# Order of the second attention's first queries, maxima and context 3 on one NeuronCore

## The chip, the core and the metric

The kernel runs on one core of a Trainium2 chip. Its engines work side by side and meet at semaphores: TensorE (PE) multiplies matrices and transposes, VectorE (DVE) and ScalarE (ACT) read its results out of the eight PSUM banks, GpSimd (POOL) computes between on-chip buffers, and SyncE (SP) mostly issues transfers (DMA); ACT issues some too. Each engine takes its instructions strictly in the order in which the program lists them, so an instruction that waits holds back everything behind it on the same engine.

The metric is the device time of one execution in microseconds (us), lower being better. Three executions of the kernel before took 1768.25, 1769.01 and 1778.95 us.

## What is computed

A block of a transformer with two layers: `x` is 16 sequences of 100 tokens with 512 features, and each attention looks at a context of 16 x 361 rows. Layer 0 has a linear attention and a mixture of experts; layer 1 has a softmax attention and a second mixture of experts. Cut to the part that the change touches:

```python
def _L1_xattn_ref(query, key, value, mask, Wq, Wk, Wv, Wo):
    Q = (query @ Wq).reshape(b, q_len, 4, 4, 32)      # 16 query heads in 4 groups
    K = (key @ Wk).reshape(b, kv_len, 4, 32)          # one key head per group
    V = (value @ Wv).reshape(b, kv_len, 4, 32)
    scores = jnp.einsum('bqghd,bkgd->bghqk', Q / math.sqrt(32), K)
    scores = scores + slopes * (key position - query position)
    w = jax.nn.softmax(jnp.where(mask, scores, neg), axis=-1)
    return jnp.einsum('bghqk,bkgd->bqghd', w, V).reshape(b, q_len, 512) @ Wo
x = x + tanh(g_ffn[0]) * _L0_ffn_ref(layernorm(x), ...)
x = x + tanh(g_xattn[1]) * _L1_xattn_ref(layernorm(x), ctx, ctx, ...)
```

## The kernel before

Matrices in float32 are split into a high and a low float16 half, and each product is three passes (high by high, high by low, low by high). With 4 chunks of 128 features that makes 12 matmuls for one result of 128 rows. `product` (line 1955) issues them; all carry line 1960 in the profile.

The second attention has a beginning and then 16 rounds, one for each sequence, here called batch. The beginning does three kinds of work:

* **Queries.** The 1600 tokens are cut into four chunks of 400. For each chunk `c`, PE does four query products `m` (128 query features each). ACT copies the high half out of PSUM (line 1170), DVE subtracts it for the low half (line 1861) and so frees the bank. The four products use banks 0, 1, 2 and again 0. When a chunk is done, ACT issues 4 transfers (line 1175) and SP 8 (line 706) that lay the rows out in `Q1`.
* **Keys and values** of batches 0, 1 and 2. `context1(b)` on ACT (line 993) makes the high half of the context, POOL the low half (line 858), and SP can load the next context over the same buffer only when POOL is done (line 700). PE does `keys1(b)`, ACT and DVE read it out (lines 1151, 1855), SP stores and reloads it (lines 711 to 717); PE does `values1(b)` and ACT reads it out (line 1158). Keys and values of batch 2 share bank 3, so `values1(2)` waits until DVE has read the keys.
* **Maxima.** The softmax needs a bound for each row ahead of the exponents. `largest(b, i)` is one pair of heads: two matmuls on PE (line 2332), one reduction on DVE (line 1868). The pairs take turns in two pairs of PSUM banks, so pair `n` waits for the reduction of pair `n - 2`. When 8 pairs are reduced, DVE scales them (`bounded`, line 1872), PE transposes them (`maxima`, line 2340), ACT and DVE split them (lines 1182, 1876), and SP writes them into `Q1` with 2 transfers (line 722).

After that comes the first round. It opens with `scores(0, 0)` on PE (line 2371), which waits for those 2 transfers and for the last query products to leave banks 1, 2 and 0. ACT's exponents follow (line 1194).

Nothing plans this order at run time: it is written out by hand for each engine. SP's own list around the place is `keys1(2)`, `context1(4)`, `queries1(2)`, `maxima(0)`, `queries1(3)`. Its `context1(4)` begins with `sp.wait_ge(ctx_split, b + B)`, which is the end of POOL's split of context 3.

Of the kernel before, what the change touches and what calls it, by code (L numbers as in the profile page):

```python
# [29 lines left out]
KC = D // P  # L30
# [5 lines left out]
NCH = 4  # L36
# [70 lines left out]


AHEAD = 5
RING = [("m", 0, i) for i in range(NPAIR)] + [("t", 0, 0)] + [("m", 1, i) for i in range(AHEAD)]  # L110
for _b in range(B):
    _next, _later, _last = ([_b + n] if 0 <= _b + n < B else [] for n in (1, 2, -1))
# [71 lines left out]
def build(nc, a, out, stop=4):  # L184
    with ExitStack() as ctx:
# [365 lines left out]
        def ring_bank(kind, b, i=0):  # L551

            return 4 + 2 * (RING_AT[kind, b, i] % 2)
# [325 lines left out]
        def _(act):  # L879
# [109 lines left out]
            def context1(b):  # L989
                act.wait_ge(ctx_loaded, 16 * (b + B + 1))  # L990
                if b >= 2:
                    act.wait_ge(v_full, b - 1)
                nc.scalar.activation(ctx_p[b % 2][0], ctx_f, ACT.Copy).then_inc(ctx_hi, 1)  # L993
# [152 lines left out]
            if stop >= 3:  # L1146
                def keys1(b):
                    act.wait_ge(k_full, b + 1)
                    if b >= 2:
                        act.wait_ge(k_stored, 32 * (b - 1))  # L1150
                    nc.scalar.activation(kst[b % 2][:, 1, :], psum[:, (5, 5, 3)[min(b, 2)], 0:SK], ACT.Copy, scale=1.0 / WS).then_inc(k_hi, 1)

                def values1(b):
                    act.wait_ge(v_full, b + 1)
                    if b >= N_KEPT:
                        act.wait_ge(pv_full, 2 * (b - N_KEPT + 1))
                    for t, (t0, tn) in enumerate(KT):
                        ins = nc.scalar.activation(v1[b % N_KEPT][0:tn, t, :].rearrange("p (x c) -> p x c", x=2)[:, :, 0:4 * HD - HD]
                                                   .rearrange("p x (y c) -> p x y c", c=HD)[:, :, 0::2, :],
                                                   psum[0:tn, (6, 6, 3)[min(b, 2)], t * P:(t + 1) * P].rearrange("p (x y c) -> p x y c", x=2, y=2),  # L1160
                                                   ACT.Copy, scale=1.0 / WS)
                    ins.then_inc(v_ready, 1)

                def queries1(c):
                    pl = plan["q", 1]
                    for m in range(KC):
                        pl.written(act, f"q{m}", c)
                        if c >= 2 and m == 0:
                            act.wait_ge(q1_loaded[c % 2], 16 * 12 * (c // 2))
                        nc.scalar.activation(qst[c % 2][0][:, m, :], psum[:, pl.bank(f"q{m}"), 0:CW], ACT.Copy, scale=QS).then_inc(hi_done.sem, 1)  # L1170

                def queries1_rows(c):
                    act.wait_ge(hi_done.sem, hi["q", 1].at(c, KC - 1))
                    for r in range(4):
                        act.dma_start(Q1[KHI:KHI + HD, :, c * CW:(c + 1) * CW].rearrange("p (m r) t -> p m r t", r=4)[:, :, r, :],
                                      qst[c % 2][0][HD * r:HD * (r + 1)]).then_inc(q1_loaded[c % 2], 16)

                def maxima(b):
                    act.wait_ge(mT_full, b + 1)
                    if b >= 2:  # L1180
                        act.wait_ge(m_loaded[b % 2], 32 * (b // 2))
                    nc.scalar.activation(mrow[b % 2][0], psum[0:NH, ring_bank("t", b), 0:S], ACT.Copy).then_inc(m_hi, 1)
# [31 lines left out]
                values1(1)  # L1214
                queries1(1)
                queries1_rows(1)
                context1(3)
                keys1(2)
                values1(2)
                for c in range(2, NCH):  # L1220
                    queries1(c)
                    queries1_rows(c)
                maxima(0)
                for b in range(B):
                    exponents(b, 0)
                    if b:
# [21 lines left out]
        def _(dve):  # L1248
# [601 lines left out]
            if stop >= 3:  # L1850
# [7 lines left out]
                def queries1(c, m):  # L1858
                    pl = plan["q", 1]
                    dve.wait_ge(hi_done.sem, hi["q", 1].at(c, m))  # L1860
                    nc.vector.scalar_tensor_tensor(out=qst[c % 2][1][:, m, :], in0=psum[:, pl.bank(f"q{m}"), 0:CW], scalar=QS,
                                                   in1=qst[c % 2][0][:, m, :], op0=ALU.mult, op1=ALU.subtract).then_inc(pl.free_sem(f"q{m}"), 1)
                    pl.free_after(dve, f"q{m}", c)
                    nc.vector.engine_nop().then_inc(q1_low, 1)

                def largest(b, i):
                    dve.wait_ge(m_full, b * NPAIR + i + 1)
                    nc.vector.reduce_max(negm[b % 2][0:S, 2 * i:2 * i + 2], psum[0:S, ring_bank("m", b, i):ring_bank("m", b, i) + 2, 0:SK], AX_X, negate=True).then_inc(m_read, 1)  # L1868
# [5 lines left out]
                def maxima(b):  # L1874
                    dve.wait_ge(m_hi, b + 1)
                    nc.vector.tensor_tensor(mrow[b % 2][1], psum[0:NH, ring_bank("t", b), 0:S], mrow[b % 2][0], ALU.subtract).then_inc(m_low, 1)
# [32 lines left out]
                for m in range(KC):  # L1909
                    queries1(1, m)  # L1910
                keys1(2)
                for c in range(2, NCH):
                    for m in range(KC):
                        queries1(c, m)
                        largest(0, (c - 2) * KC + m)
                bounded(0)
                maxima(0)
                for i in range(AHEAD):
                    largest(1, i)
                for b in range(B):  # L1920
                    after, later = b + 1 < B, b + 2 < B
                    if after:
# [31 lines left out]
        def _(pe):  # L1954
# [327 lines left out]
            def values1(b):  # L2282
                bank = (6, 6, 3)[min(b, 2)]
                if b == 0:
                    plan["blk", 0, NBLK[0] - 1].free_after(pe, "d10")
                elif b == 1:
                    pe.wait_ge(v_ready, 1)
                else:
                    pe.wait_ge(k_low, b + 1)
                for t, (t0, tn) in enumerate(KT):  # L2290
                    product(psum[0:tn, bank, t * P:(t + 1) * P], lambda h, k: ctx_p[b % 2][h][:, k, t0:t0 + tn], lambda h, k: wk1[h][:, k, P:2 * P],
                            v_full if t == 2 else None)
# [8 lines left out]
            if stop >= 3:  # L2301
# [34 lines left out]
                def maxima(b):  # L2336

                    ring("t", b)
                    pe.wait_ge(max_ready, b + 1)
                    nc.tensor.transpose(psum[0:NH, ring_bank("t", b), 0:S], negc[b % 2][0:S, :], ident[0:S, 0:S]).then_inc(mT_full, 1)  # L2340
# [52 lines left out]
                values1(1)  # L2393
                queries1(1)
                keys1(2)
                values1(2)
                for c in range(2, NCH):
                    queries1(c, lambda m: largest(0, (c - 2) * KC + m))
                maxima(0)
                for i in range(AHEAD):  # L2400
                    largest(1, i)
                for b in range(B):
                    after, later = b + 1 < B, b + 2 < B
                    scores(b, 0)
# [121 lines left out]
```

## Time and profile before

| what | value |
|---|---|
| median of three executions | 1769.01 us |
| their range | 1768.25 to 1778.95 us |
| the profiled execution, its own time | 1778.28 us |
| its span, first to last instruction | 1776.4 us |
| TensorE busy, share of the span | 1654.0 us, 93% |
| VectorE, ScalarE, GpSimd busy | 1069.8, 715.9, 314.9 us |
| mean granted TensorE clock | 0.974 of full speed |

The profiled execution was itself 9.3 us slower than the median. The 2 us between its span and its time lie around the first and last instruction. The stretch that the change reorders runs from about 1062 to 1101 us of the span. In a timeline row the first number is the start in us from the span's start, the second the time from the start to the end of all instructions merged into it; an idle time stands in brackets with what ended it. The granted clock is 1.00 at full speed (2.4 GHz) and 0.50 at the lower level (1.2 GHz).

### The profile page before, as it was taken

How to read it: one execution, taken by the hardware profiler on the slowest of the kernel's cores; microseconds unless marked ns; L12 is line 12 of the kernel's file. 1: busy time of each engine (PE TensorE's matmuls, PEld its weight loads, DVE VectorE, ACT ScalarE, POOL GpSimd, SP SyncE). 2: the span in 40 equal slices, each digit the busy share in tenths (PEclk: the TensorE clock that was granted, in tenths of full speed). 3: DMA queues.
4: the chain of work that ended last, by engine and by line, in shares of the span. 5: the costliest groups of instructions: out<-in, count | busy, mean ns of one | idle time of the engine just before them, and what ended most of it. 6: DMA issues, size and time to landing. Idle time of an engine off the chain costs nothing.

```text
span 1776.4 us, 34600 instructions
## 1 busy us (share of the span) xinstructions
PE 1654.0 (93%) x13867; PEld 1061.6 (60%) x13867; DVE 1069.8 (60%) x1902; ACT 715.9 (40%) x1126; POOL 314.9 (18%) x330
## 2 busy tenths in 40 slices
PE   1979999999799999999999987999988899999999
PEld 0446666666555577876455554555543565787764
DVE  4745555555466587774563644666653667777755
ACT  2331222222143277774222342555541433777631
POOL 0010111111050212112130111111100502212154
PEclk9999999999899999999999997999997999999999
DMA  5011111111122288975222034333201123888734
GB/s 211 1 34 35 35 35 35 35 35 34 42 90 101 97 285 319 318 247 155 77 84 76 18 90 120 90 91 88 75 15 62 67 102 125 313 318 303 251 109 144
DMA packets 86652, 211.48 MB, mean 119 GB/s; under 512 B 17913, under 2 KB 42041, under 8 KB 85497
## 3 DMA queue, kind: packets, MB, share of 16 engines
q1 hardware_dynamic: 62800, 159.73, 27.0%
q0 software_dynamic: 9280, 30.42, 5.5%
q10 hardware_dynamic: 14448, 19.55, 3.1%
q8 instruction: 93, 1.52, 0.4%
q14 instruction: 31, 0.25, 0.0%
HBM read 173.05 MB, written 31.99 MB: 115 GB/s over the span
## 4 chain that ended last, share of the span: by engine, by line
PE 86%; DVE 6%; ACT 3%; issue 2%; ACTq 1%; DMA 1%; SPq 0%; POOL 0%; DVEq 0%
PE psum L1960 55%; PE psum L2197 7%; PE psum L2242 6%; PE psum L2387 4%; PE psum L2083 3%; PE psum L2332 2%; PE psum L2068 2%; PE psum L2371 2%; DVE work L1868 2%; PE psum L2216 1%; PE psum L2094 1%; ACTq L921 1%; PE psum L1973 1%; DVE work L1700 1%; DMA work<-in_ctxT 1%
## 5 line engine op out<-in xcount | busy, mean ns | idle before, releaser
L1960 PE MATMUL psum<-big,work 128*128 128x256 f16 (+3 forms) x2880 | 259.6, 251 | 7.6 <-DVE big L1780 7.4
L1960 PEld LDWEIGHTS psum<-big,work 128*128 128x128 f16 (+1 forms) x2880 | 240.5, 106 | 33.8 <-issue 10.4
L1960 PE MATMUL psum<-nT_hi,work 128*128 128x400 f16 (+1 forms) x1088 | 212.4, 338 | 0.3 <-issue 0.3
L1960 PE MATMUL psum<-wproj,work 128*128 128x512 f16 (+3 forms) x1152 | 163.7, 302 | 5.6 <-DVE wproj L1855 5.6
L1960 PE MATMUL psum<-work,wproj 128*128 128x361 f16 x960 | 159.6, 322 | 6.8 <-issue 5.3
L1960 PEld LDWEIGHTS psum<-nT_hi,work 128*128 128x128 f16 (+1 forms) x1088 | 110.4, 102 | 78.0 <-issue 6.2
L2197 PE MATMUL psum<-work,big 128*128 128x512 f16 (+3 forms) x663 | 149.3, 384 | 5.2 <-DVE x L1747 4.5
L1868 DVE TENSOR_REDUCE work<-psum 100x2 f32<-100x722 f32 x128 | 112.8, 903 | 46.9 <-PE psum L2332 45.7
L1960 PEld LDWEIGHTS psum<-wproj,work 128*128 128x128 f16 (+1 forms) x1152 | 96.7, 110 | 66.9 <-DVE wproj L1855 6.0
L1960 PEld LDWEIGHTS psum<-work,wproj 128*128 128x128 f16 x960 | 93.3, 99 | 65.6 <-issue 7.2
L2242 PE MATMUL psum<-work,big 128*128 128x512 f16 (+1 forms) x576 | 130.9, 379 | 0.0
L1774 DVE SCALAR_TENSOR_TENSOR work<-wproj,work 128x1408 f16<-128x1408 f32 (+1 forms) x60 | 99.8, 1666 | 32.8 <-ACT work L1063 32.8
L1960 PE MATMUL psum<-nT_lo,work 128*128 128x400 f16 (+1 forms) x544 | 116.7, 338 | 0.0
L2197 PEld LDWEIGHTS psum<-work,big 128*128 128x128 f16 (+3 forms) x663 | 65.1, 99 | 84.7 <-issue 12.4
L822 POOL TENSOR_TENSOR work<-work 128x1444 f16<-128x1444 f32 x16 | 46.8, 2926 | 358.5 <-ACT work L960 358.5
L1774 DVE SCALAR_TENSOR_TENSOR work<-work 128x1408 f16<-128x1408 f32 (+1 forms) x60 | 98.4, 1661 | 9.3 <-ACT work L1063 9.3
L2242 PEld LDWEIGHTS psum<-work,big 128*128 128x128 f16 (+1 forms) x576 | 56.2, 98 | 59.2 <-DVE big L1789 0.3
L1063 ACT ACTIVATE work<-wproj 128x1408 f16<-128x1408 f32 (+1 forms) x60 | 84.1, 1405 | 14.4 <-ACT big L1123 14.4
L1045 ACT ACTIVATE big<-psum 128x400 f32<-128x400 f32 x44 | 22.1, 503 | 163.5 <-PE psum L1960 163.5
L1063 ACT ACTIVATE work<-work 128x1408 f16<-128x1408 f32 (+1 forms) x60 | 83.9, 1399 | 2.1 <-ACT big L1123 2.1
L1747 DVE SCALAR_TENSOR_TENSOR x<-psum,shared,x 128x512 f32<-128x512 f32 (+1 forms) x78 | 57.5, 747 | 44.6 <-PE psum L2197 44.4
L858 POOL TENSOR_TENSOR work<-work 128x1444 f16<-128x1444 f32 x16 | 46.8, 2923 | 211.2 <-ACT work L993 211.2
(222 smaller groups left out, 2590.7 us busy)
## 6 DMA issues: line engine op xcount, KB each, us to landing
wproj<-in_w_expert SPq DMA_DIRECT2D x40, 704.0 KB, 6.0
work<-in_w_expert SPq DMA_DIRECT2D x40, 704.0 KB, 5.7
work<-in_ctxT SPq DMA_DIRECT2D x32, 722.0 KB, 4.5
wproj<-in_w_expert SPq DMA_DIRECT2D x20, 768.0 KB, 5.6
work<-in_w_expert SPq DMA_DIRECT2D x20, 768.0 KB, 7.0
ys_d<-big ACTq DMA_DIRECT2D x24, 512.0 KB, 6.8
xn_d<-norm SPq DMA_DIRECT2D x26, 256.0 KB, 2.0
big<-in_w_attn SPq DMA_DIRECT2D x6, 1024.0 KB, 13.0
```

What stands on the lines that cost most here:

```text
L822: nc.gpsimd.tensor_tensor(ctx_p[b % 2][1], ctx_f, ctx_p[b % 2][0], ALU.subtract).then_inc(ctx_split, 1)
L858: nc.gpsimd.tensor_tensor(ctx_p[b % 2][1], ctx_f, ctx_p[b % 2][0], ALU.subtract).then_inc(ctx_split, 1)
L1063: nc.scalar.activation(wsp[par][0][:, p0:p1], wstage[staged][:, p0:p1], ACT.Copy, scale=WS).then_inc(gw_hi, 1)
L1747: nc.vector.scalar_tensor_tensor(out=x[0:tn, t, :], in0=psum[0:tn, 4 + t % 4, :], scalar=shared[0:tn, t:t + 1], in1=x[0:tn, t, :], op0=ALU ...
L1774: nc.vector.scalar_tensor_tensor(out=wsp[par][1][:, p0:p1], in0=wstage[staged][:, p0:p1], scalar=WS, in1=wsp[par][0][:, p0:p1], op0=ALU.mu ...
L1868: nc.vector.reduce_max(negm[b % 2][0:S, 2 * i:2 * i + 2], psum[0:S, ring_bank("m", b, i):ring_bank("m", b, i) + 2, 0:SK], AX_X, negate=Tru ...
L1960: ins = nc.tensor.matmul(dst, stationary(sh, k), moving(mh, k), start=n == 0, stop=n == total - 1)
L2068: ins = nc.tensor.matmul(psum[0:tn, pl.bank(f"kf{2 * t + half}.{b}"), m * P:(m + 1) * P], kT[sh][r, m, t0:t0 + tn], bd_k[mh][r, half * P:( ...
L2083: ins = nc.tensor.matmul(psum[FD * i:FD * (i + 1), pl.bank(f"kv0.{b}"), p * VW:(p + 1) * VW], kf[0:tn, t, p * P + FD * i:p * P + FD * (i + ...
L2197: ins = nc.tensor.matmul(psum[0:tn, 4 + t % 4, :], hT[sh][0:mn, m, t * P:t * P + tn], wsp[par][mh][0:mn, 2 * bn + m * D:2 * bn + (m + 1) * D],
L2242: ins = nc.tensor.matmul(psum[:, 4 + q, :], hg[sh][0:mn, m, q * P:(q + 1) * P], w[mh][0:mn, 2 * GN + m * D:2 * GN + (m + 1) * D], start=m ...
L2387: ins = nc.tensor.matmul(psum[2 * HD * i:2 * HD * (i + 1), 3, 0:4 * S], v1[b % N_KEPT][0:tn, t, at:at + 2 * HD], PT[n % N_SLOT][0:tn, t, : ...
```

## The change

No arithmetic is added or removed. Four things are reordered within the beginning of the second attention.

1. ACT makes the high half of context 3 after the query chunk 2 and its transfers, no longer ahead of the keys of batch 2. POOL and SP have no edit, but both wait for this step.
2. `values1(2)` stands behind the first query product of chunk 2 and its two maxima pairs, no longer ahead of them. On ACT its readout comes behind the second query copy of chunk 2.
3. The eight maxima pairs of batch 0 come two behind each of the four query products of chunk 2, no longer one behind each of the eight products of chunks 2 and 3.
4. `maxima(0)` and the first five pairs of batch 1 come between the products of chunk 3 (one, one, two, one), no longer behind all of them.

```diff
+FIRST_MAXIMA = ((0,), (1,), (2, 3), (4,))
@@ ScalarE
-                context1(3)
-                keys1(2)
-                values1(2)
-                for c in range(2, NCH):
-                    queries1(c)
-                    queries1_rows(c)
-                maxima(0)
+                keys1(2)
+                queries1(2, lambda m: values1(2) if m == 1 else None)
+                queries1_rows(2)
+                context1(3)
+                queries1(3, lambda m: maxima(0) if m == 0 else None)
+                queries1_rows(3)
@@ VectorE
-                for c in range(2, NCH):
-                    for m in range(KC):
-                        queries1(c, m)
-                        largest(0, (c - 2) * KC + m)
+                for m in range(KC):
+                    queries1(2, m)
+                    for i in range(2):
+                        largest(0, 2 * m + i)
                 bounded(0)
-                maxima(0)
-                for i in range(AHEAD):
-                    largest(1, i)
+                for m in range(KC):
+                    queries1(3, m)
+                    if m == 0:
+                        maxima(0)
+                    for i in FIRST_MAXIMA[m]:
+                        largest(1, i)
@@ TensorE
                 keys1(2)
-                values1(2)
-                for c in range(2, NCH):
-                    queries1(c, lambda m: largest(0, (c - 2) * KC + m))
-                maxima(0)
-                for i in range(AHEAD):
-                    largest(1, i)
+                def first_maxima(m):
+                    for i in range(2):
+                        largest(0, 2 * m + i)
+                    if m == 0:
+                        values1(2)
+                def next_maxima(m):
+                    if m == 0:
+                        maxima(0)
+                    for i in FIRST_MAXIMA[m]:
+                        largest(1, i)
+                queries1(2, first_maxima)
+                queries1(3, next_maxima)
```

ScalarE from the transfers of query chunk 1 on, in the order before (`L993` is context 3, `L1151` the keys and `L1158` the values of batch 2, `L1170` query copies, `L1182` the maxima of batch 0, `L1194` the exponents):

```order
L1175 DMA big<-work 32x4x400 x4
L993 ACTIVATE work<-work 128x1444
L1151 ACTIVATE wproj<-psum 128x361
L1158 ACTIVATE wproj<-psum 128x2x2x32 x2
L1158 ACTIVATE wproj<-psum 105x2x2x32
L1170 ACTIVATE work<-psum 128x400 x4
L1175 DMA big<-work 32x4x400 x4
L1170 ACTIVATE work<-psum 128x400 x4
L1175 DMA big<-work 32x4x400 x4
L1182 ACTIVATE big<-psum 16x100
L1194 ACT_TABLE_LOAD
```

The same place in the changed kernel, where `L994`, `L1152`, `L1159`, `L1171`, `L1178`, `L1185` and `L1197` are the same lines:

```order
L1178 DMA big<-work 32x4x400 x4
L1152 ACTIVATE wproj<-psum 128x361
L1171 ACTIVATE work<-psum 128x400 x2
L1159 ACTIVATE wproj<-psum 128x2x2x32 x2
L1159 ACTIVATE wproj<-psum 105x2x2x32
L1171 ACTIVATE work<-psum 128x400 x2
L1178 DMA big<-work 32x4x400 x4
L994 ACTIVATE work<-work 128x1444
L1171 ACTIVATE work<-psum 128x400
L1185 ACTIVATE big<-psum 16x100
L1171 ACTIVATE work<-psum 128x400 x3
L1178 DMA big<-work 32x4x400 x4
```

The keys now follow the transfers at once, context 3 stands behind chunk 2's transfers, and the values and the maxima are drawn in between query copies.

TensorE from the keys of batch 2 on, in the changed kernel (`128x361` the keys, `128x128` and `105x128` the values, `128x400` a query product in its three passes, `100x361` maxima pairs of two matmuls each):

```order
L1965 MATMUL psum<-work,wproj 128x361 x12
L1965 MATMUL psum<-nT_hi,wproj 128x400 x4
L1965 MATMUL psum<-nT_lo,wproj 128x400 x4
L1965 MATMUL psum<-nT_hi,wproj 128x400 x4
L2337 MATMUL psum<-work,big 100x361 x4
L1965 MATMUL psum<-wproj,work 128x128 x24
L1965 MATMUL psum<-wproj,work 105x128 x12
L1965 MATMUL psum<-nT_hi,wproj 128x400 x4
```

Before, the two rows of the values stood directly behind the keys, and behind each query product there was one pair (`x2`) instead of two (`x4`).

SyncE in the changed kernel, from the load of context 4 on (`L701` the load, `L707` a query chunk's 8 transfers, `L723` a batch's 2 maxima transfers):

```order
L701 DMA work<-in_ctxT 128x1444
L707 DMA big<-work 32x4x400 x8
L723 DMA big<-big 1x16x100 x2
L707 DMA big<-work 32x4x400 x8
L723 DMA big<-big 1x16x100 x2
L701 DMA work<-in_ctxT 128x1444
```

This list is the same as before, with line numbers one lower there. Its first row still waits for POOL's half of context 3, which now comes later.

## Rows read from the trace of the kernel before

**Rows 1.** The page: the span, and the chain that ended last, by engine.
```profile
span 1776.4 us, 34600 instructions
PE 86%; DVE 6%; ACT 3%; issue 2%; ACTq 1%; DMA 1%; SPq 0%; POOL 0%; DVEq 0%
```
**Rows 2.** Timeline of PE: start, us, engine, line, operation, tiles, count, idle before.
```profile
1052.17 2.17 PE L1960 MATMUL psum<-wproj,work 128*128 128x128 f16 x36
...
1069.96 4.02 PE L1960 MATMUL psum<-wproj,work 128*128 128x128 f16 x36 [5.63 <-DVE wproj L1855]
...
1076.43 0.47 PE L2332 MATMUL psum<-work,big 103*100 103x361 f16 x2
1076.74 0.84 PE L1960 MATMUL psum<-nT_hi,wproj 128*128 128x400 f16 x4
...
1078.77 0.47 PE L2332 MATMUL psum<-work,big 103*100 103x361 f16 x2
...
1083.45 0.47 PE L2332 MATMUL psum<-work,big 103*100 103x361 f16 x2
1084.91 0.84 PE L1960 MATMUL psum<-nT_hi,wproj 128*128 128x400 f16 x4 [0.99 <-DVE work L1861]
...
1096.57 0.25 PE L2340 MATMUL psum<-ident,work 100*16 100x100 f32 x1 [2.14 <-DVE work L1872]
...
1100.97 1.21 PE L2371 MATMUL psum<-big,work 103*128 103x400 f16 x3
```
**Rows 3.** Timeline of ACT; ACTq rows are the issuing of transfers.
```profile
1063.03 3.85 ACTq L1175 DMA_DIRECT2D big<-work  x4
1067.56 1.41 ACT L993 ACTIVATE work<-work 128x1444 f16<-128x1444 f32 x1 [4.56 <-DMA work<-in_ctxT]
1068.87 0.46 ACT L1151 ACTIVATE wproj<-psum 128x361 f16<-128x361 f32 x1
...
1084.19 2.57 ACTq L1175 DMA_DIRECT2D big<-work  x4
...
1112.99 1.26 ACT L1194 ACTIVATE work<-psum,cols 128x1200 f32<-128x1200 f32 x1 [0.30 <-PE psum L2371]
```
**Rows 4.** Clock by stretch: PE busy us (instructions), granted clock, DMA share, GB/s.
```profile
1064.40:1069.90 5.50, 0.00 (x0) 0.85 1.07 280
1069.90:1074.00 4.10, 4.04 (x37) 0.50 0.81 182
...
1076.00:1083.00 7.00, 7.00 (x44) 1.00 0.43 143
...
1108.00:1112.00 4.00, 4.00 (x15) 0.50 0.18 28
```
**Rows 5.** Timeline of DVE.
```profile
1077.78 0.91 DVE L1868 TENSOR_REDUCE work<-psum 100x2 f32<-100x722 f32 x1
...
1084.19 0.57 DVE L1861 SCALAR_TENSOR_TENSOR work<-psum,work 128x400 f16<-128x400 f32 x1 [0.82 <-ACT work L1170]
...
1096.25 0.17 DVE L1872 TENSOR_SCALAR work<-work 100x16 f32<-100x16 f32 x1
```
**Rows 6.** Timeline of POOL: the low half of context 3.
```profile
1069.05 2.92 POOL L858 TENSOR_TENSOR work<-work 128x1444 f16<-128x1444 f32 x1 [10.46 <-ACT work L993]
```
**Rows 7.** Timeline of SP: issuing of transfers.
```profile
1063.69 6.74 SPq L706 DMA_DIRECT2D big<-work  x8
...
1074.96 0.61 SPq L700 DMA_DIRECT2D work<-in_ctxT  x1
1084.85 5.44 SPq L706 DMA_DIRECT2D big<-work  x8
1097.85 1.21 SPq L722 DMA_DIRECT2D big<-big  x2
```
**Rows 8.** Landing of line 722's transfers (maxima), six issues from 1097.9 to 1124.4 us.
```profile
DMA to landing us min/median/max: 1.6/1.7/2.4
```
**Rows 9.** Landing of line 706's transfers (queries), 32 issues from 1051.7 to 1103.7 us.
```profile
DMA to landing us min/median/max: 2.2/3.0/5.7
```

More of the change, by code:

```diff
@@ L1162, in values1, with queries1 @@
                     ins.then_inc(v_ready, 1)
-                def queries1(c):
+                def queries1(c, between=None):
                     pl = plan["q", 1]
@@ L1170, in queries1 @@
                         nc.scalar.activation(qst[c % 2][0][:, m, :], psum[:, pl.bank(f"q{m}"), 0:CW], ACT.Copy, scale=QS).then_inc(hi_done.sem, 1)
+                        if between:
+                            between(m)
                 def queries1_rows(c):
```

## The prediction, made before the changed kernel was run

> **What bounds the kernel now.** I read the page first. Its chain of work that ended last is 86% TensorE [rows 1], so a stretch counts by how soon PE gets through it. The change touches only the stretch between the keys of batch 2 and the first scores, so I then read PE's timeline there [rows 2] and, for every gap, the engine that ended it.
>
> There are three losses. First, PE stands for 5.63 us ahead of the values of batch 2 (until 1069.96). The timeline of ACT [rows 3] shows why. ACT ended its transfers of query chunk 1 at 1066.88 (1063.03 + 3.85). Then it waited for the load of context 3 to land (1067.56), spent 1.41 us on it, and only then read the keys (1068.87). Context 3 is not needed for the keys of batch 2; it just stands ahead of them. Second, the idle time lowers the clock: 0.50 from 1069.9 to 1074.0, against 1.00 from 1076 to 1083 [rows 4]. Third, at the end of the stretch PE waits 2.14 us for the scaled maxima (1096.57) and then works off pairs at the rate of DVE until the scores begin at 1100.97 [rows 2].
>
> Work alone would be much shorter. From the end of the keys (1069.96 - 5.63 = 1064.33; a product may start about 0.2 earlier, since ends overlap, so 1064.1) to the first scores there are: the values, 36 matmuls, about 2.0 us at full clock (the 2.17 of the row at 1052.17 less the overlap); 8 query products of 2.03 us (1076.74 to 1078.77) = 16.2; 13 maxima pairs of 0.31 us (1076.43 to 1076.74) = 4.0; one transpose, 0.1 [rows 2]. That is 22.3 us of work in 36.9 us (1064.1 to 1100.97).
>
> **The change on PE, step by step.** I follow the new order with these durations. L stands for one maxima pair.
>
> *Keys of batch 2.* ACT reads them right after its transfers, at 1067.0 instead of 1068.87. PE's values started 1.09 us after that read began (1068.87 to 1069.96) [rows 2, 3], so they can start at 1068.1.
>
> *First product of chunk 2.* Meanwhile PE does the product and two L: 1064.1 + 2.03 + 0.62 = 1066.8. It then waits 1.3 us in place of 5.6. This remaining gap is a term with an unknown: whether it lowers the clock. The nearest rows are the gap of 0.99 us at 1084.91, inside a stretch that kept 1.00 afterwards, and the gap of 5.63, which brought 0.50. What the low clock cost before is 2.4 us: from the values' start to the first L took 6.47 (1069.96 to 1076.43) where 2.0 + 2.03 was enough [rows 2]. So the bounds are 0 and 2.4; 1.3 is far nearer to 0.99, and I take 0. The values end at 1070.1.
>
> *Pace of chunk 2.* Per product PE needs 2.03 + 0.62 = 2.65 us. DVE needs 0.57 for the low half and 2 x 0.91 for the reductions [rows 5], 2.4 and with its gaps 2.5. PE stays the slower one, but the second L must wait for the reduction two back, once about 0.3. The fourth product ends at 1077.7. Then product 0 of chunk 3 needs bank 0 back, which took 1.46 us after a product's end (1083.45 to 1084.91) and will again: 1079.2.
>
> *Chunk 3.* Four products, the transpose and five L are 8.1 + 0.1 + 1.6 = 9.8 us. The transpose comes 2 us behind the last pair of batch 0, so the wait of 2.14 goes: the scaling is done when PE gets there. What is late next are the maxima's copies, because ACT now does chunk 2's transfers and context 3 first; I count 0.3 us for it. At the end a new wait appears: the scores need the last query product out of its bank, 1.46 us, with only one L of 0.31 to cover it: 1.1. PE is ready for the scores at 1079.2 + 9.8 + 0.3 + 1.1 = 1090.4, which is 10.6 us earlier than before.
>
> **The change on the other queues.** This is where I take part of the gain back. The scores also wait for the 2 transfers of batch 0's maxima, and SP issues them behind the load of context 4 and the 8 transfers of chunk 2. Before, that cost nothing: context 3 was split by 1071.97 [rows 6], SP was past the load at 1075.6, and it did the chunk's transfers at 1084.85 to 1090.3, long before the maxima at 1097.85 [rows 7]. Now the wait of the load is late, and all of SP's list waits behind it. ACT began chunk 2's transfers 0.74 us after the last product's end (1083.45 to 1084.19) and took 2.57 [rows 3]; so now 1077.7 + 0.74 + 2.57 = 1081.0. Context 3 on ACT starts at 1081.1, POOL starts 1.49 later and takes 2.92 (1067.56, 1069.05) [rows 3, 6]: 1085.5. SP then issues the load (0.61), the chunk's 8 transfers (5.44 before; 6.74 when ACT issued at the same time) and the maxima: the second of those is issued at 1085.5 + 0.6 + 5.4 + 0.6 = 1092.1, or 1093.4 at the slower rate [rows 7]. ACT does issue chunk 3's transfers at 1089.5 to 1092, so I take a value between, 1092.6.
>
> Landing is the second unknown. The maxima's transfers landed in 1.6 to 2.4 us [rows 8] when nothing of SP was in front of them. The query transfers, which follow each other without a gap, took 2.2 to 5.7, with a median of 3.0 [rows 9]. The bounds are 1.6 and 5.7. The maxima now follow such a train directly, so I take a little under its median, 2.5: the scores start at 1095.1.
>
> The Trainium skill, in "DMA: Bandwidth & Descriptors", section "Queues, rings and completion order", says that each DMA engine consumes a queue's descriptors in ring order and that a transfer's semaphore increment lands only after every earlier write of that DMA engine. It speaks against this change: the small maxima transfers cannot overtake the eight big ones. By it one would use 3.0 instead of 1.7, 0.6 later and 0.8 earlier than my value.
>
> **The sum.** The scores start at 1095.1 instead of 1100.97: 5.9, rounded 6.0 us gained. What follows keeps its order. The next rounds should be 6.0 us earlier as a whole: PE is their bound, and the clock, which was 0.50 until about 1112 before [rows 4], will be low again because PE stands for 4.7 us ahead of the scores; I count that as equal. The fourth exponents wait for all query transfers. They ran at 1112.99, 12.0 us after the first scores [rows 2, 3], so now at 1107.1; chunk 3's transfers, issued 1093.2 to 1099.9 and landing by 1105.6 at the slowest, are just in time. Against the profiled execution that is 1778.28 - 6.0 = 1772.3 us. That execution was 9.3 us above the median of the runs shown, spread over the whole program, so for the median I subtract the same: **1769.0 - 6.0 = 1763.0 us**.
>
> **The rivals.**
>
> *The scores do not wait for SP (0.10).* Then PE starts them at 1090.4: 10.6 us gained. The clock also stays up, as PE never stands long. It was 0.50 for the first scores: 3 matmuls took 1.21 us, and the keys of batch 3 a full 4.0 in a stretch at 0.50 [rows 2, 4]; saved about 3 us. 13.6 in all, 1755.4 us. For it speaks that the maxima's rows are ready early, near 1084. Against it stands SP's order, which leaves no way round.
>
> *The clock falls at the 1.3 us gap (0.12).* The values and the next product then run at 0.50, 2.4 us more. All behind moves by 2.4, SP's queue too: 3.6 us gained, 1765.4 us.
>
> *Slower: the maxima's transfers land late (0.06).* Its place is the landing in front of the scores. With the slower issue (1093.4) and the largest landing seen, 5.7, the scores start at 1099.1, still 1.9 us early. It decides from 7.6 us of landing on; at 9 us the scores are 1.4 us late, and the time is 1770.4 us. For it: ACT's 4 and SP's 8 transfers and a context load meet in the same 10 us, and the DMA share was 1.07 in the last such place [rows 4]. Against it: no landing over 5.7 among 32 issues in that crowd.
>
> *Nothing remains (0.12).* The first round is slowed by something that the shift uncovers, such as the fourth exponents, and the kernel is as before, 1767 to 1769 us.
>
> The forecast itself has 0.60.
>
> **How the numbers follow.** The forecast's own range is 4 to 8 us of gain, 1761 to 1765. To hold 8 in 10 I reach down to the case without SP's wait, 1756, and up to 1770, which takes in the two weak cases. Of three executions before, one was 10 us above the others, so the median of the changed kernel can fall in that group too; this adds 1 us: **1756 to 1771**. One per cent is 17.7 us, about what a measurement of this kernel can tell from no change. No case with a mechanism reaches it on either side; what is left is such a spread between executions. Faster by over 1%: 0.03. Within 1%: 0.94. Slower by over 1%: 0.03.
>
> **What would show each step.** In the changed kernel's profile: the values of batch 2 begin some 1.3 us after the two pairs ahead of them, with the clock at 1.00 through chunks 2 and 3. The transpose of the maxima has no wait over 0.3 us. POOL's split of context 3 runs at about 1082.6, SP's load of context 4 is ended by it, and SP's chunk 2 transfers follow directly. PE then shows an idle time of 4 to 5 us ahead of the first scores, ended by a transfer. I am wrong if that idle time is missing (more gained), if the clock is 0.50 in chunk 2 (less), or if the second half of the kernel does not keep the shift.

## The result and the profile after

The changed kernel takes 1761.56 us (median of 10 executions, 1759.59 to 1769.95). The kernel before, in the same comparison, takes 1769.49 us (10 executions, 1768.25 to 1778.95). The ratio is 0.9947, 95% interval 0.9929 to 0.9964: half a per cent faster, 7.9 us by the medians. 1763.0 was predicted, with a range of 1756 to 1771. The changed kernel's profiled execution took 1763.02 us, with a span of 1761.1.

The page after: the chain is still 86% TensorE, as in [rows 1].

```profile
span 1761.1 us, 34600 instructions
PE 86%; DVE 6%; ACT 3%; issue 2%; ACTq 2%; POOL 1%; DMA 0%; SPq 0%; DVEq 0%
```

PE's timeline of the reordered stretch answers to [rows 2]:

```profile
1061.63 2.03 PE L1965 MATMUL psum<-work,wproj 128*128 128x361 f16 x12
...
1067.35 2.18 PE L1965 MATMUL psum<-wproj,work 128*128 128x128 f16 x36 [1.04 <-DVE wproj L1857]
...
1078.36 0.84 PE L1965 MATMUL psum<-nT_hi,wproj 128*128 128x400 f16 x4 [0.68 <-DVE work L1863]
...
1080.39 0.25 PE L2345 MATMUL psum<-ident,work 100*16 100x100 f32 x1
...
1095.29 1.16 PE L2376 MATMUL psum<-big,work 103*128 103x400 f16 x3 [6.66 <-DMA big<-big]
...
1102.60 2.70 PE L1965 MATMUL psum<-work,wproj 128*128 128x361 f16 x12
```

The gap ahead of the values is 1.04 us where it was 5.63. The transpose of the maxima (line 2345) has no wait where it had 2.14. In their place stands one large idle time: 6.66 us ahead of the first scores, ended by a transfer. The other queues show what stands behind that transfer, ACT, POOL and SP in this order:

```profile
1077.64 2.65 ACTq L1178 DMA_DIRECT2D big<-work  x4
1080.39 1.41 ACT L994 ACTIVATE work<-work 128x1444 f16<-128x1444 f32 x1 [2.78 <-issue]
```
```profile
1081.87 2.92 POOL L859 TENSOR_TENSOR work<-work 128x1444 f16<-128x1444 f32 x1 [23.95 <-ACT work L994]
```
```profile
1084.82 0.35 SPq L701 DMA_DIRECT2D work<-in_ctxT  x1
1085.21 5.21 SPq L707 DMA_DIRECT2D big<-work  x8
1090.47 1.25 SPq L723 DMA_DIRECT2D big<-big  x2
```

SP issues the load of context 4 0.03 us after POOL ends (1084.79), nearly 10 us later than in [rows 7], and the maxima behind it. The clock by stretch, as in [rows 4] (PE busy us, instructions, granted clock, DMA share, GB/s):

```profile
1064.40:1069.90 5.50, 4.46 (x52) 1.00 1.06 263
...
1076.00:1083.00 7.00, 6.30 (x38) 1.00 0.42 95
1083.00:1090.00 7.00, 5.50 (x32) 1.00 0.62 167
1090.00:1095.00 5.00, 0.00 (x0) 0.87 1.05 220
1095.00:1097.00 2.00, 1.72 (x6) 0.50 0.71 162
```

It stays at 1.00 through chunks 2 and 3 (also in the two rows left out, from 1069.9 to 1076.0) and falls to 0.50 when PE has stood at the scores.

**Where the gain lies.** Executions reach this stretch at different times (the keys of batch 2 start between 1058 and 1063 us), so all kernels are compared by lengths: A is the time from the start of those keys to the first scores, B from the same start to the first scores of the second round, and C from there to the first product of the output projection. Differences between executions ahead of the stretch then fall out.

| kernel | A | B | C | median of its executions |
|---|---|---|---|---|
| before, profiled at 1778.28 | 38.67 | 53.73 | 240.06 | 1769.49 |
| changed | 33.66 | 47.44 | 232.91 | 1761.56 |

The stretch with its first round gives 6.3 us. C is dealt with under the last experiments. Each length comes from one profile. A second profile of the changed kernel (e11) has A 0.5 and B 0.2 us shorter; in it PE waited 0.43 us ahead of the values, not 1.04. Differences in A under 1 us are therefore not read as effects of an edit.

### The profile page after: what moved, and what is told of

The parts are those of the page before. It is cut to its first block, busy times and chain, and to the rows that moved or that the text cites. A ratio compares the mean times of both kernels' runs of the same rounds, so it can differ in the third digit from the quotient of the medians.

```text
span 1761.1 us, 34600 instructions
## 1 busy us (share of the span) xinstructions
PE 1641.1 (93%) x13867; PEld 1056.6 (60%) x13867; DVE 1069.9 (61%) x1902; ACT 715.5 (41%) x1126; POOL 314.7 (18%) x330
## 4 chain that ended last, share of the span: by engine, by line
PE 86%; DVE 6%; ACT 3%; issue 2%; ACTq 2%; POOL 1%; DMA 0%; SPq 0%; DVEq 0%
PE psum L1965 55%; PE psum L2202 7%; PE psum L2247 6%; PE psum L2392 4%; PE psum L2088 3%; PE psum L2337 2%; PE psum L2073 2%; PE psum L2376 2%; DVE work L1870 1%; PE psum L2221 1%; PE psum L2099 1%; ACTq L922 1%; PE psum L1978 1%; DVE work L1702 1%; PE psum L1991 0%
## 5 line engine op out<-in xcount | busy, mean ns | idle before, releaser
L1776 DVE SCALAR_TENSOR_TENSOR work<-wproj,work 128x1408 f16<-128x1408 f32 (+1 forms) x60 | 99.9, 1667 | 32.8 <-ACT work L1064 32.8
```

Of the source, the lines that this page charges most:

```text
L1776: nc.vector.scalar_tensor_tensor(out=wsp[par][1][:, p0:p1], in0=wstage[staged][:, p0:p1], scalar=WS, in1=wsp[par][0][:, p0:p1], op0=ALU.mu ...
```

## The experiments

Theory A: the idle time ahead of the first scores is SP's list, which stands behind POOL's half of context 3. Rival B: the transfers themselves land late, or ACT and DVE make the maxima late. Rival C: part 1 (context 3 later) costs, or brings, by itself what theory A puts down to the combination. All lengths in us; "against before" is the ratio of the executions with its 95% interval.

| kernel | A | B | C | median | against before |
|---|---|---|---|---|---|
| e1, SP: maxima ahead of the load | 27.23 | 44.04 | 234.43 | 1758.18 | 0.9921 (0.9895 to 0.9948) |
| e2, SP: maxima behind chunk 3 | 35.56 | 50.06 | 235.97 | 1764.48 | 0.9972 (0.9956 to 0.9988) |
| e3, part 1 alone | 35.84 | 50.01 | 232.93 | 1764.37 | 0.9967 (0.9954 to 0.9981) |
| e4, parts 2 to 4 alone | 31.24 | 47.27 | 232.92 | 1760.11 | 0.9931 (0.9904 to 0.9957) |
| e6, e1 and ACT's transfers to SP | 27.30 | 40.92 | 236.01 | 1754.04 | 0.9898 (0.9874 to 0.9922) |
| e7, wait kept, load behind | 30.78 | 45.76 | 240.05 | 1763.25 | 0.9963 (0.9936 to 0.9991) |
| e8, no part 4 | 32.74 | 47.03 | 232.91 | 1759.99 | 0.9934 (0.9910 to 0.9958) |
| e9, e6 and keys of batch 3 early | 28.25 | 40.82 | 232.91 | 1754.15 | 0.9918 (0.9890 to 0.9946) |
| e10, e1 without part 4 | 31.09 | 46.06 | 234.44 | 1762.08 | 0.9955 (0.9933 to 0.9977) |
| e11, changed again | 33.15 | 47.20 | 232.93 | 1760.76 | 0.9938 (0.9917 to 0.9959) |

### e1: SP's list reordered

```diff
-                context1(4)
                 queries1(2)
                 maxima(0)
+                context1(4)
                 queries1(3)
```

> The changed kernel with SP's list reordered: chunk 2's 8 transfers, then the 2 maxima transfers, then the load of context 4, then chunk 3. Theory A (the idle time of 6.7 us ahead of the first scores is SP's list standing behind POOL's half of context 3): chunk 2's transfers go at about 1079 and end by 1084.5, the maxima follow at once, land by 1087.5, and the scores start when the last query product has left its bank, near 1089.7. The idle time falls to 1 to 1.5 us, the clock stays at 1.00 in the first round, another 2 to 3 us: 7 to 8.5 us faster than the changed kernel, 15 us faster than before. Rival B (the maxima's transfers are late because of landing in a crowded queue, or because ACT and DVE make the maxima late): the idle time stays above 4 us and the gain over the changed kernel is under 2.5 us.

SP's rows, and PE's at the first and second scores:

```profile
1078.78 5.46 SPq L707 DMA_DIRECT2D big<-work  x8
1084.28 1.23 SPq L723 DMA_DIRECT2D big<-big  x2
1085.56 0.58 SPq L701 DMA_DIRECT2D work<-in_ctxT  x1
```
```profile
1090.09 0.67 PE L2376 MATMUL psum<-big,work 103*128 103x400 f16 x3 [1.05 <-issue]
1090.60 0.80 PE L2337 MATMUL psum<-work,big 103*100 103x361 f16 x4
1094.57 1.18 PE L2376 MATMUL psum<-big,work 103*128 103x400 f16 x3 [3.17 <-ACT work L1197]
```

The idle time falls from 6.66 to 1.05 us, and A by 6.4. Theory A stands, and rival B falls as the main cause. But only 3.4 us reach the second round and the median, less than half of what I expected: a new wait of 3.17 us appears ahead of the second scores. They need the first exponents, and ACT is late with those:

```profile
1089.30 2.56 ACTq L1178 DMA_DIRECT2D big<-work  x4
1091.95 1.28 ACT L1197 ACT_TABLE_LOAD   x1 [2.68 <-issue]
1093.25 1.26 ACT L1197 ACTIVATE work<-psum,cols 128x1200 f32<-128x1200 f32 x1
```

ACT first issues chunk 3's 4 transfers and loads its table. In the changed kernel both lay inside the idle time.

### e2: the suspected wait made longer

```diff
                 queries1(2)
-                maxima(0)
                 queries1(3)
+                maxima(0)
```

> The changed kernel with the suspected wait made longer: SP issues chunk 3's 8 transfers ahead of the 2 maxima transfers. Theory A: the maxima are issued 5.2 us later (8 issues of 0.65), the idle time ahead of the first scores grows from 6.7 to about 12, the kernel is 5 to 5.5 us slower than the changed one, so 2 to 4 us faster than before. Rival B (SP's order is not what ends the wait): under 2 us slower than the changed kernel.

B grows by 2.6 us and the median by 2.9, so neither expectation fits. SP's order does set the end, but of the 5.2 us of later issuing only 3.0 show in the idle time (9.69 us ahead of the first scores where it was 6.66). SP's rows, and the landing of the two maxima transfers in e2 and then in the changed kernel:

```profile
1083.03 0.35 SPq L701 DMA_DIRECT2D work<-in_ctxT  x1
1083.43 10.43 SPq L707 DMA_DIRECT2D big<-work  x16
1093.90 10.64 SPq L723 DMA_DIRECT2D big<-big  x4
```
```profile
DMA to landing us min/median/max: 1.8/2.0/2.2
```
```profile
DMA to landing us min/median/max: 3.9/4.0/4.0
```

So the wait is not SP's order alone: a part of it, about 2 us, is landing.

### e3 and e4: the change in halves

e3 is the kernel before with `context1(3)` behind chunk 2's transfers on ACT, nothing else. e4 is the changed kernel with it back in front:

```diff
+                context1(3)
                 keys1(2)
                 queries1(2, lambda m: values1(2) if m == 1 else None)
                 queries1_rows(2)
-                context1(3)
```

> The kernel before with part 1 alone: ACT makes context 3 behind chunk 2's transfers; TensorE and VectorE keep the old order, values of batch 2 right behind the keys. Theory A: the keys are read at 1067.0 instead of 1068.9, so TensorE's gap ahead of the values shrinks from 5.6 to 3.8 us; the clock still falls there or not, 0 to 2.4 us. SP's list is late too, but the maxima come only at the end, so it costs nothing: 2 us faster than before, up to 4.5 if the clock stays. Rival C (context 3 later costs by itself, in SP's list, also in the old order): same as before or slower, with an idle time of TensorE ahead of the first scores that ends with a transfer.

> The changed kernel without part 1: ACT makes context 3 ahead of the keys of batch 2, as before. Theory A: the values wait until 1069.9, a gap of 3.1 us in place of 1.0, which costs 2 us, and 2.4 more if the clock falls there. But POOL is done by 1072, SP is never blocked, and the maxima are issued near 1087, so the scores start when the banks are free, near 1092, 3 us earlier than in the changed kernel, with the clock up afterwards: 3 to 5 us faster than the changed kernel (1 us if the clock falls at the gap). Rival C (the gain of the change is mostly the earlier keys): 2 to 4 us slower than the changed kernel.

PE in e3 (line numbers of that kernel), ahead of the values and of the first scores:

```profile
1063.11 3.44 PE L1961 MATMUL psum<-wproj,work 128*128 128x128 f16 x36 [3.07 <-DVE wproj L1856]
...
1093.85 1.16 PE L2372 MATMUL psum<-big,work 103*128 103x400 f16 x3 [0.49 <-DMA big<-big]
```

Part 1 alone brings 3.7 us in B, 2.8 of them in A. Its gap shrank from 5.63 to 3.07 (I had expected 3.8), the clock still fell (3.44 us instead of 2.17), and SP's late list costs 0.49 us. Rival C is out: the idle time that it named is there, but small, and the kernel is faster. The medians differ by 5.7 us, more than the 4.5 that I allowed; the part beyond B is taken up under the last experiments. PE in e4 at the same two places:

```profile
1066.79 3.40 PE L1965 MATMUL psum<-wproj,work 128*128 128x128 f16 x36 [2.95 <-DVE wproj L1857]
...
1090.40 0.67 PE L2376 MATMUL psum<-big,work 103*128 103x400 f16 x3 [1.05 <-issue]
```

Parts 2 to 4 alone bring 6.5 us in B, as much as all four together (6.3). They pay at the values (2.95 us and a clock of 0.50), and do not pay ahead of the scores. They pay again at the exponents, 3.16 us as in e1, which is why A is 2.4 us shorter than in the changed kernel and B only 0.2. Parts 1 and 2 to 4 do not add up: 3.7 and 6.5 make 6.3. Part 1 helps at the keys and harms SP's list, and most of the harm shows only when everything else has moved forward. For the case that the clock falls at the gap, as it did, I had expected e4 1 us ahead of the changed kernel; it is 1.5 in the medians and 0.2 in B. The wait for the exponents I had left out.

### e7: the wait kept, the load's traffic moved

```diff
-                context1(4)
+                sp.wait_ge(ctx_split, 4 + B)
                 queries1(2)
                 maxima(0)
+                context1(4)
                 queries1(3)
```

> The changed kernel, with SP still standing at POOL's half of context 3, but the load of context 4 issued behind the maxima's transfers instead of ahead of chunk 2's. It keeps the wait and takes away the load's traffic ahead of the maxima. Theory B2 (in the changed kernel the maxima took about 4 us to land because 722 KB of context were in flight): the maxima land in about 2 us, the first scores start 2.0 to 2.5 us earlier. Rival (the wait alone is the cost, landing is 2 us either way): only the 0.4 us of one issue are gained.

A is 2.9 us shorter than in the changed kernel (0.8 of it is a shorter gap ahead of the values, 0.20 us). The maxima land in 2.5 to 2.7 us instead of 4.0, although the load is now issued right behind them. So the load ahead of them makes 1.3 to 1.5 us of the landing, which is theory B2 in the main. Over the profiles with the load ahead, the landing goes with how long ago its 722 KB were issued: 5.7 us ago (changed) 4.0; 6.4 us (e8) 3.1; 6.6 us (e3) 3.2; 10.9 us (e2) 2.0. In e1 and e4 SP issued no load within 10 us ahead of them, and the maxima went directly behind the 8 query transfers, and took 1.7, as in the kernel before, where those had ended 7.6 us earlier. So the train of query transfers alone costs nothing.

Two things qualify this. The load itself had landed when the changed kernel's maxima were issued: it took 5.0 us from 1084.82, and they went at 1090.47. What it left behind was a backlog. The eight query transfers behind it took 3.4 to 4.5 us each to land, where in e1 they took 2.2 to 3.6, and from the maxima's issue to their landing the DMA share was 1.03, where it was 0.40 in e1 and e4. And e7's 2.6 is still 0.9 above 1.7: there, as in the changed kernel, ScalarE issues its 4 transfers of chunk 3 at the same moment (1085.62 to 1088.29 around 1086.74), while in e1 and e4 its last 4 had been issued 3.6 us before. No run moves those 4 alone, so what the 0.9 us belong to is not shown.

The times do not follow: 1763.25 us, against 1761.56 for the changed kernel and 1759.99 for e8 on the same chip as e7. Its profile has C at 240.05, 7.1 us above e8's.

### e8 and e10: without part 4

In e8 `maxima(0)` and the first five pairs of batch 1 stand behind chunk 3 again, on all three engines; e10 is the same with SP's list of e1.

```diff
-                queries1(3, next_maxima)
+                queries1(3)
+                maxima(0)
+                for i in range(AHEAD):
+                    largest(1, i)
```

> The changed kernel without part 4: the maxima of batch 0 and the first five pairs of batch 1 stand behind all products of chunk 3 again. Theory A: the first scores wait for SP's transfers until the same moment, 33.7 us after the keys of batch 2, so part 4 is hidden in this change: the same as the changed kernel within 0.5 us in the stretch. Rival (part 4 is a large part of the gain): 2 to 4 us slower than the changed kernel.

> The version e1 (SP's list reordered), without part 4: maxima of batch 0 and the first five pairs of batch 1 behind all products of chunk 3. Theory A: with SP no longer late, part 4 is uncovered: the first scores come 4 to 6 us later than in e1 (27.2 us after the keys of batch 2), as they now wait for maxima and pairs; since e1 stands 3 us at its exponents anyway, the second round starts 1.5 to 3 us later: 1.5 to 3 us slower than e1. Rival: part 4 is worth nothing here either, within 0.5 us of e1.

PE in e8 waits twice, first for the maxima's copy, then 0.38 us for the transfer:

```profile
1088.24 1.66 PE L2337 MATMUL psum<-work,big 103*100 103x361 f16 x4 [4.11 <-DVE big L1879]
...
1092.13 1.16 PE L2376 MATMUL psum<-big,work 103*128 103x400 f16 x3 [0.38 <-DMA big<-big]
```

Part 4 is hidden in this change: B is 47.0 with and without it, and the idle time has only another name. With SP's list repaired (e10 against e1) it is worth 3.9 us in A, where I had expected 4 to 6, and 2.0 in B, as expected. The medians differ by 3.9, more than the expected 1.5 to 3; those two ran on different chips.

### e6 and e9: the next bounds

```diff
-                        for to, h in ((KLO, 0), (KHI2, 1)):
+                        for to, h in ((KLO, 0), (KHI2, 1)) + (((KHI, 0),) if c == NCH - 1 else ()):
@@ ScalarE
                 queries1(3, lambda m: maxima(0) if m == 0 else None)
-                queries1_rows(3)
```

> The version with SP's list reordered (e1), and chunk 3's 4 transfers that ScalarE issued now issued by SP with its own 8. In e1 the first exponents waited for ScalarE to issue these 4 (2.6 us) and load its table (1.3 us), and TensorE stood 3.2 us. Theory A2: that was the next bound. The exponents start 2.5 us earlier, TensorE's idle time ahead of the second scores falls to about 1 us, the clock stays at 1.00 and saves 2 us more: 3 to 4.5 us faster than e1, 15 us faster than before. Rival: the clock falls all the same in the first round, since TensorE is sparsely busy there: 2 us faster than e1 at most. Second rival: SP's 12 transfers are now too late for the fourth exponents, and nothing is gained.

```profile
1090.45 0.67 PE L2375 MATMUL psum<-big,work 103*128 103x400 f16 x3 [1.05 <-issue]
1090.95 0.80 PE L2336 MATMUL psum<-work,big 103*100 103x361 f16 x4
1092.47 0.73 PE L2375 MATMUL psum<-big,work 103*128 103x400 f16 x3 [0.72 <-ACT work L1197]
```

The exponents' wait falls from 3.17 to 0.72 us, B by 3.1 and the median by 4.1. The wait is as theory A2 had it, the clock is not: it fell to 0.50 from 1093.8 us on, so the part of the gain that A2 put down to the clock did not come; the medians show 1.0 us more than B. This is the best version, 1754.04 us, with e9 beside it. e9 puts `keys1(3)` on PE ahead of the first scores:

> The version e6, with the keys of batch 3 on TensorE issued ahead of the first scores instead of between the third and fourth scores of the first round. In e6 TensorE stands 1.05 us ahead of the first scores for a bank, and the keys ran at a clock of 0.50 (3.5 us instead of 2.0). Theory: the keys fill the gap, run at 1.00 and keep the clock up for a while; the second round's first scores come 2 to 4 us earlier than in e6 (40.9 us after the keys of batch 2), the kernel is 2 to 4 us faster than e6. Rival: the clock falls all the same in the first round, only the gap is filled and the keys gain 1.5: 1 to 2.5 us.

```profile
1085.03 2.03 PE L1964 MATMUL psum<-work,wproj 128*128 128x361 f16 x12
...
1093.90 1.18 PE L2375 MATMUL psum<-big,work 103*128 103x400 f16 x3 [0.75 <-ACT wproj L1197]
...
1096.08 2.94 PE L1964 MATMUL psum<-wproj,work 128*128 128x128 f16 x36
```

The keys fill the gap of 1.05 us and run at the full clock, but B stays (40.8). The clock falls a little later, the values of batch 3 pay instead (2.94), and the round is held by ACT's exponents. Both expectations missed: nothing was gained (1754.15 against 1754.04 us, on different chips).

### e5, e11 and e12: where the last two microseconds are

The change gave 7.9 us, the stretch only 6.3. e5 and e12 are the kernel before, e11 the changed one, unedited.

> The kernel before, unchanged, for a second profile of it. From the keys of batch 2 to the first scores 38.7 us and to the second round's first scores 53.7 us, as in the first profile. Theory D (the 9 us between the two groups of times of one kernel is TensorE's clock in the last rounds of the attention): from the second round's first scores to the output projection 232.9 us, as in the profiles of all other kernels, where the first profile of before showed 240.1, and so a time near 1770. Rival: that stretch takes 240 again and the time is still near 1770.

> The changed kernel once more, for runs beside those of e9 and e10 on one chip and a second profile. 33.7 us from the keys of batch 2 to the first scores and 47.4 to the second round's, within 0.5 us of the first profile, and 7 to 9 us faster than before. Theory D: if this profiled execution is near 1762, the stretch from the second round's first scores to the output projection takes 232.9 us; if it is near 1770, about 240. Rival to D: the two do not go together.

> The kernel before once more, for a third profile: both so far fell on executions near 1778. Theory D: if this one is near 1769 or 1770, the stretch from the second round's first scores to the output projection takes 233 to 235 us and not 240, with the clock at 1.00 in most of the last rounds; if it is near 1778, 240 again. The stretch from the keys of batch 2 to the second round's first scores is 53.6 to 53.8 us either way. Rival: the 8 us lie elsewhere, in another stage.

| profile | its time | start of the keys | B | C | rest of the span |
|---|---|---|---|---|---|
| before, first | 1778.28 | 1062.30 | 53.73 | 240.06 | 420.31 |
| before, e5 | 1777.83 | 1061.91 | 53.59 | 240.14 | 420.36 |
| before, e12 | 1769.92 | 1059.69 | 53.44 | 236.05 | 418.92 |
| changed, first | 1763.02 | 1061.63 | 47.44 | 232.91 | 419.12 |
| changed, e11 | 1761.87 | 1061.47 | 47.20 | 232.93 | 418.40 |

The clock in the last 32 us of C, counted from the second round's first scores so that nearly the same work stands side by side: the 8 us from 200 on, then twice 12 us, for e5, e12 and e11, columns as before:

```profile
1315.50:1323.50 8.00, 7.75 (x43) 1.00 0.01 2
1323.50:1335.50 12.00, 9.47 (x40) 0.72 0.00 1
1335.50:1347.50 12.00, 8.77 (x40) 0.72 0.00 0
```
```profile
1313.13:1321.13 8.00, 7.75 (x35) 0.79 0.01 2
1321.13:1333.13 12.00, 9.38 (x57) 1.00 0.00 1
1333.13:1345.13 12.00, 8.77 (x45) 0.86 0.00 0
```
```profile
1308.67:1316.67 8.00, 7.75 (x43) 1.00 0.01 2
1316.67:1328.67 12.00, 8.31 (x49) 1.00 0.00 1
1328.67:1340.67 12.00, 8.25 (x51) 1.00 0.00 0
```

The 200 us of C ahead of these rows are alike in all 14 profiles: a clock of 1.00, and PE busy 94.3 and 92.6 us in the first and second hundred. C then goes with the falls of the clock: none where it is 232.9 (changed, e11, e3, e4, e8, e9), one short fall where it is 234.4 (e1, e10), two where it is 236 (e12, e2, e6), and a long stretch with much of it at 0.50 where it is 240 (before, e5, e7). Both executions near 1778 have C at 240, the three lower ones do not. So the direction of theory D holds, its size does not: C makes 4.1 of the 8 us, the rest is spread ahead of the stretch (2.2 to 2.6) and behind the projection (1.4). Between e12 and e11, both ordinary executions, the span differs by 8.1 us: 6.2 in B, 3.1 in C, 0.5 behind, and 1.8 the other way ahead. So a second part of the gain is the clock in the last rounds of the attention, more than 200 us behind the edit, in work that the change does not touch. The changed kernel with 6 us less ahead of it had C at 232.9 in both profiles, the kernel before never. But e2, e6 and e7, which are shorter too, had 236 to 240. Whether the change brings this, or whether few profiles fell that way, stays open; these are one to three profiles of each kernel.

## Why the prediction was right, and where it missed

* **The gap ahead of the values.** Predicted 1.3 us without a fall of the clock; measured 1.04 and 1.00. The values' low-clock cost of 2.4 us went as expected. e3 and e4 show the other side: gaps of 2.95 to 3.07 us did lower it.
* **Chunk 2 and 3.** PE free for the scores 28.1 us after the keys' start was predicted (1090.4 less 1062.3); in the changed kernel the last query product left its bank at 1089.46, 27.8 us after. The wait for the transpose is gone, as said.
* **SP's list.** The mechanism was as predicted and e1 shows it: POOL's split at 1081.87 (predicted 1082.6 with keys 0.67 us later), the load released by it, the maxima last. SP's issuing was sized a little too long: the second maxima transfer went 29.5 us after the keys, not 30.3.
* **The landing.** Here a term was mis-sized. I took 2.5 us for a transfer behind a train of eight; it took 4.0, and for another reason: e1 and e4 measured 1.7 directly behind the eight, and e7 shows that the context load ahead of them makes 1.3 to 1.5 us. In the Trainium skill, "DMA: Bandwidth & Descriptors", section "Queues, rings and completion order", stands the rule that I weighed, that a transfer's semaphore increment lands only after every earlier write of that DMA engine. No run here contradicts the rule: in e1 the first of the maxima landed at about 1086.1, behind the last of the eight at about 1085.9; the price that I drew from it, the median landing of a train, is what did not show. That price was also added up wrongly: 3.0 us would be 0.5 later than my 2.5, not 0.6. The late landing, less the 0.8 us of shorter issuing, put the first scores 33.7 us after the keys, not 32.8, and A gave 5.0 us, not 5.9. The idle time of 4 to 5 us that I named was 6.66; 1.1 of the difference is my own counting, as I had left out the time in which PE waits for the bank anyway.
* **The rounds behind.** "Equal" for the clock was a second mis-sized term: the low clock ended sooner, the keys of batch 3 took 2.70 us instead of 3.83 (the row of the kernel before stands below), and B gave 6.3 where A gave 5.0.

```profile
1108.35 3.83 PE L1960 MATMUL psum<-work,wproj 128*128 128x361 f16 x12
```

* **The rest.** "6.0 us earlier as a whole" left out the last rounds: 3.1 us between two ordinary executions, against which stand 1.8 us in the other direction ahead of the stretch.

So the sum, 6.0 against 7.9 us, came out close partly by luck: the landing, sized too small, made the forecast of the gain too large, and the clock's return and the last rounds, both left out, made it too small by more. That one per cent is about the least that can be told from no change was wrong too: the interval of 0.9929 to 0.9964 tells half a per cent. The rival without SP's wait did not happen, but e1 shows that its 13.6 us were priced wrong as well: with the wait gone, the exponents take over and 9.7 us in B are left. Nor did the late landing reach 7.6 us.

## What to carry to other kernels

When a step is moved, follow every queue that waits for it. Here a step moved later on ScalarE delayed GpSimd, and through one wait the whole of SyncE's list, eleven transfers long, the last two of which TensorE needed; moving one line of that list and giving SyncE four more transfers doubled the gain (15.9 us). Edits that hide behind the same wait do not add up, so each was worth something else alone than together.

## What the runs showed of the hardware

* Two transfers of 3 KB took 1.7 us to land directly behind eight of 100 KB, but 4.0 us when a 722 KB load had been issued 5.7 us before them as well, 3.1 at 6.4 us, 2.0 at 10.9 us. The landing goes, not in strict order, with how busy the DMA engines are from issue to landing: a share of 0.23 to 0.40 with 1.7 us, 0.46 with 2.0, 0.89 to 0.97 with 2.6 to 3.2, 1.03 with 4.0.
* In this stretch TensorE's clock kept 1.00 after a single idle time of up to 1.04 us in full work and fell to 0.50 in those of 2.95 us and more. The length of one idle time does not settle it: in e6 the clock began to fall after two of 1.05 and 0.72 us within 3.1 us, and was at 0.50 from 1093.8 us on.
* One kernel's executions differ by 8 us in two groups. Half of it (4.1 us) was the granted clock in the last rounds: in the 24 us that begin 208 us after the second round's first scores it was 0.72 in one group, and 1.00 and 0.86 in the two halves in the other.
